# One joint real-and-imaginary DFT matmul for q and for k, with mirrored frequencies copied by ScalarE

## The diff under test

q and k are each transformed by one matmul against a matrix FC of 128 columns. Columns 0 to 67 give real parts (64 to 67 those of frequencies that have no imaginary part), and columns 68 to 127 the imaginary parts that go with rows 4 to 63. Twelve frequencies (two patches, six each) are not in FC: each is the mirror of one that is, and ScalarE copies it to rows 96 to 107, the imaginary part with the opposite sign. ScalarE evacuates each of the two results in four activations (real, imaginary, mirrored real, mirrored imaginary), eight in all instead of four. v still has a real and an imaginary matmul. All spectra stand on 108 rows (NR) instead of 80, with unused rows zero in the inverse matrices. The products with v and the cross spectra have two buffers instead of four. Three small operations of the layernorm (variance to its scaled form with epsilon, and a Newton step) move from VectorE to GpSimd, where they become four. The constant matrices are put into the new order of rows at the start, by small loads and small VectorE operations.

```diff
+NR = 108
+MIR, SRC = 96, 32
+NIM = 64
+ROWS = []
+for a_ in range(2):
+
+    ROWS += [(0 + 2 * a_, a_, 0, 4, 2, 0), (64 + 2 * a_, a_, 0, 4, 2, 4),
+             (4 + 14 * a_, a_, 0, 1, 8, 1), (12 + 14 * a_, a_, 0, 1, 6, 2),
+             (44 + 10 * a_, a_, 6, 1, 2, 2), (46 + 10 * a_, a_, 0, 1, 8, 3),
+             (SRC + 6 * a_, a_, 1, 1, 3, 0), (SRC + 3 + 6 * a_, a_, 1, 1, 3, 4)]
+    ROWS += [(MIR + 6 * a_ + 3 * h_ + i_, a_, 7 - i_, 1, 1, 4 * h_) for h_ in range(2) for i_ in range(3)]
...
+        has_im = cols[:, 37:38]
...
-        dft_bank = (2, 3, 0, 1, 2, 3)
+        dft_bank = (0, 1, 2, 3)
...
-                            pe.wait_ge(ft_done, b * EMPTIED + out_(n - 1, t - 1, 2 + q) + 1)
+                            pe.wait_ge(ft_done, b * EMPTIED + out_(n - 1, t - 1, q) + 1)
...
-                    for k in range(6):
-
-                        if k in (2, 3) and t >= 3:
-                            pe.wait_ge(ft_done, b * EMPTIED + tout(n, t, k - 1) + 1)
-                        if k >= 4:
-                            pe.wait_ge(ft_done, b * EMPTIED + out_(n, t, k - 4) + 1)
-                        mm(psum[0:NF2, dft_bank[k], 0:SBN], (FR, FI)[k % 2][:, :],
-                           hdw[:, t % 4, :, (k // 2) * E:(k // 2) * E + E],
+
+                    for k, (matrix, part) in enumerate(((FC, 0), (FC, 1), (FR, 2), (FI, 2))):
+
+                        if k < 2 and t >= 3:
+                            pe.wait_ge(ft_done, b * EMPTIED + tout(n, t, k + 1) + 1)
+                        cols_ = 128 if k < 2 else NR
+                        mm(psum[0:cols_, dft_bank[k], 0:SBN], matrix[:, :], hdw[:, t % 4, :, part * E:part * E + E],
                            start=True, stop=True).then_inc(dft_done, 1)
...
                 def rstds(n, t):
-                    act.wait_ge(var_done, b * 2 * NSB + 2 * n + 2)
+                    act.wait_ge(veps_done, b * NSB + n + 1)
                     if t >= 1:
-                        act.wait_ge(lr_dve, b * 2 * NSB + 2 * n)
-                    fn(lnst[:, 2, :], lnst[:, 1, :], ACT.Ln).then_inc(lr_act, 1)
+                        act.wait_ge(lr_pool, b * 3 * NSB + 3 * n)
+                    fn(lnst[:, 2, :], lnst[:, 1, :], ACT.Ln, scale=-2.0).then_inc(lr_act, 1)
                     act.wait_ge(lr_act, b * 3 * NSB + 3 * n + 1)
                     fn(lnst[:, 3, :], lnst[:, 2, :], ACT.Exp, scale=-0.5).then_inc(lr_act, 1)
...
-                def spectrum(n, t):
-                    if t >= 2:
+                def spectrum(n, t, c):
+                    if t >= 2 and c == 0:
                         act.wait_ge(prod_done, b * NSB + n - 1)
-                    for c in range(4):
-                        act.wait_ge(dft_done, b * USES + use(n, t, c) + 1)
-                        fn(spec[:, t % 2, c, :], psum[0:NF2, dft_bank[c], 0:SBN], ACT.Copy).then_inc(ft_done, 1)
+                    act.wait_ge(dft_done, b * USES + use(n, t, c) + 1)
+                    z = psum[:, dft_bank[c], 0:SBN]
+                    re, im = spec[:, t % 2, 2 * c, :], spec[:, t % 2, 2 * c + 1, :]
+                    fn(re[0:MIR], z[0:MIR], ACT.Copy)
+                    fn(im[0:NIM], z[NIM:128], ACT.Copy, scale=has_im[NIM:128])
+
+                    fn(re[MIR:NR], z[SRC:SRC + NR - MIR], ACT.Copy)
+                    fn(im[MIR:NR], z[NIM + SRC:NIM + SRC + NR - MIR], ACT.Copy, scale=-1.0).then_inc(ft_done, 1)
...
+                pool.wait_ge(ln_ready, b + 1)
+
+                def variance_eps(n, t):
+                    if t >= 1:
+                        pool.wait_ge(lr_pool, b * 3 * NSB + 3 * n)
+                    pool.wait_ge(var_done, b * NSB + n + 1)
+                    pool.sem_inc(pool_go, 1)
+                    nc.gpsimd.tensor_scalar(lnst[:, 1, :], lnst[:, 0, :], -0.5 / E, -0.5e-5, ALU.mult,
+                                            ALU.add).then_inc(veps_done, 1)
+
+                def newton(n, t):
+
+                    if t >= 1:
+                        pool.wait_ge(cat_done, b * NSB + n)
+                    pool.wait_ge(lr_act, b * 3 * NSB + 3 * n + 3)
+                    pool.sem_inc(pool_go, 1)
+                    tt(lnst[:, 5, :], lnst[:, 4, :], lnst[:, 1, :], ALU.mult).then_inc(lr_pool, 1)
+                    pool.wait_ge(lr_pool, b * 3 * NSB + 3 * n + 1)
+                    pool.sem_inc(pool_go, 1)
+                    nc.gpsimd.tensor_scalar(lnst[:, 5, :], lnst[:, 5, :], 1.5, None, ALU.add).then_inc(lr_pool, 1)
+                    pool.wait_ge(lr_pool, b * 3 * NSB + 3 * n + 2)
+                    pool.sem_inc(pool_go, 1)
+                    tt(lnst[:, 7, :], lnst[:, 5, :], lnst[:, 3, :], ALU.mult).then_inc(lr_pool, 1)
+
+                def layer1(m, s, g):
+                    if s >= 3:
+                        newton(m - 3, s - 3)
+                    if 2 <= s < NSB + 2:
+                        variance_eps(m - 2, s - 2)
+
+                bodies(pool, layer1, NSB, 3, LBODY)
...
+            def frequencies(dst, c0, src, a, ky, step, n, kx):
+                f = NF * a + 5 * ky + kx
+                v.tensor_scalar(dst[:, c0:c0 + n], src[:, f:f + 5 * step * (n - 1) + 1:5 * step], -SCALE, None, ALU.mult)
+
+            for row, a_, ky, step, n_, kx in ROWS:
+                frequencies(FR, row, fr_in, a_, ky, step, n_, kx)
+                frequencies(FI, row, fi_in, a_, ky, step, n_, kx)
+                if row < MIR:
+                    frequencies(FC, row, fr_in, a_, ky, step, n_, kx)
+                if 4 <= row < NIM:
+                    frequencies(FC, NIM + row, fi_in, a_, ky, step, n_, kx)
...
                 def v_times_param(n, t):
-                    if t >= 4:
-                        dve.wait_ge(outs_done, b * NSB + n - 3)
-                    for c in (4, 5):
+                    if t >= 2:
+                        dve.wait_ge(outs_done, b * NSB + n - 1)
+                    for c in (2, 3):
                         dve.wait_ge(dft_done, b * USES + use(n, t, c) + 1)
-                        v.tensor_tensor(vspec[:, t % 4, c - 4, :].rearrange("p (b e) -> p b e", e=E),
-                                        psum[0:NF2, dft_bank[c], 0:SBN].rearrange("p (b e) -> p b e", e=E),
-                                        param[:, :].unsqueeze(1).to_broadcast([NF2, BLK, E]),
+                        v.tensor_tensor(vspec[:, t % 2, c - 2, :].rearrange("p (b e) -> p b e", e=E),
+                                        psum[0:NR, dft_bank[c], 0:SBN].rearrange("p (b e) -> p b e", e=E),
+                                        param[:, :].unsqueeze(1).to_broadcast([NR, BLK, E]),
                                         ALU.mult).then_inc(vft_done, 1)
...
                 def variances(n, t):
                     dve.wait_ge(dsq_done, b * 3 * NSB + 3 * n + 3)
+                    if t >= 1:
+                        dve.wait_ge(veps_done, b * NSB + n)
                     v.tensor_reduce(lnst[:, 0, :], devsq.rearrange("p j b e -> p (j b) e"), AX.X,
                                     ALU.add).then_inc(var_done, 1)
-                    dve.wait_ge(var_done, b * 2 * NSB + 2 * n + 1)
-                    v.tensor_scalar(lnst[:, 1, :], lnst[:, 0, :], 1.0 / E, 1e-5, ALU.mult,
-                                    ALU.add).then_inc(var_done, 1)
 
                 def normalised(n, t):
-                    dve.wait_ge(lr_act, b * 3 * NSB + 3 * n + 3)
-                    v.scalar_tensor_tensor(lnst[:, 5, :], lnst[:, 4, :], -0.5, lnst[:, 1, :],
-                                           ALU.mult, ALU.mult).then_inc(lr_dve, 1)
-                    dve.wait_ge(lr_dve, b * 2 * NSB + 2 * n + 1)
-                    v.scalar_tensor_tensor(lnst[:, 7, :], lnst[:, 5, :], 1.5, lnst[:, 3, :],
-                                           ALU.add, ALU.mult).then_inc(lr_dve, 1)
-                    dve.wait_ge(lr_dve, b * 2 * NSB + 2 * n + 2)
+                    dve.wait_ge(lr_pool, b * 3 * NSB + 3 * n + 3)
```

More of the change, by code:

```diff
@@ L66, in build @@
         WORK = 12612
-        AREA = 46200
+        AREA = 45400
         arena = sb("arena", [128, AREA])
@@ L97, in build @@
         WB = sb("WB", [128, 2, E4])
-        param = sb("param", [NF2, E])
+        param = sb("param", [NR, E])
         WP = sb("WP", [128, 3, C])
[L100 to L103, removed]
+        FC = sb("FC", [128, 128])
+        FR = sb("FR", [128, NR])
+        FI = sb("FI", [128, NR])
+        GR = sb("GR", [NR, 128])
+        GI = sb("GI", [NR, 128])
         hring = work[:, 0:HR * 260].rearrange("p (r w) -> p r w", w=260)
@@ L141, in build @@
         hdw = carve(128, 4 * BLK * E4).rearrange("p (k b n) -> p k b n", k=4, b=BLK)
-        spec = carve(NF2, 2 * 4 * SBN).rearrange("p (k a n) -> p k a n", k=2, a=4)
-        vspec = carve(NF2, 4 * 2 * SBN).rearrange("p (k a n) -> p k a n", k=4, a=2)
-        over = carve(NF2, 6 * SBN).rearrange("p (a n) -> p a n", a=6)
+        spec = carve(NR, 2 * 4 * SBN).rearrange("p (k a n) -> p k a n", k=2, a=4)
+        vspec = carve(NR, 2 * 2 * SBN).rearrange("p (k a n) -> p k a n", k=2, a=2)
```

(109 more changed lines are left out.)

## What the kernel has to compute

```python
# layer 1 (x is normalised by groups first, and the result is added to x)
hidden = jnp.einsum('bchw,oc->bohw', x, w_hidden)          # 64 -> 304 channels
hdw = lax.conv_general_dilated(hidden, w_dw, ..., feature_group_count=E4)   # 3 x 3
q, k, v, v_value = jnp.split(hdw, 4, axis=1)
qf = jnp.fft.rfft2(_patch(q))
kf = jnp.fft.rfft2(_patch(k))
vf = _replace_denormals(jnp.fft.rfft2(_patch(v)) * fft_param)
qk = _replace_denormals(qf * kf)
qka, v_a, v_p = jnp.abs(qk), jnp.abs(vf), phase of vf
qkp = phase of qf - phase of kf      # after _replace_denormals
out1 = irfft2(v_a * exp(i qkp)); out2 = irfft2(qka * exp(i v_p)); out3 = irfft2(qka * exp(i qkp))
out1, out2, out3 = layernorms over the 76 channels
cat = jnp.concatenate([v_value * out1, v_value * out2, v_value * out3], axis=1)
return jnp.einsum('bchw,oc->bohw', cat, w_proj)
```

## Where the time went without the edit

| | |
|---|---|
| time, median of three | 27163.17 us (27160.27 to 27168.4) |
| profiled execution | 27167.3 us, span 27165.5 us |
| TensorE matmul, busy | 25201.5 us (93%) |
| VectorE, busy | 24012.8 us (88%) |
| ScalarE, busy | 18651.0 us (69%) |
| GpSimd, busy | 1396.3 us (5%) |
| mean granted TensorE clock | 0.966 |

### One profiled run, no edit

One profiled execution on the slowest core, in us unless ns is written; L12 is line 12 of the kernel. 1 busy time (PEld: TensorE's weight loads), 2 busy tenths in 40 slices (PEclk: granted clock), 3 DMA queues, 4 the chain that ended last, 5 costly groups with the idle time before them and its releaser, 6 DMA issues.

```text
span 27165.5 us, 392186 instructions
## 1 busy us (share of the span) xinstructions
PE 25201.5 (93%) x108858; PEld 15962.0 (59%) x108858; DVE 24012.8 (88%) x43712; ACT 18651.0 (69%) x32088; POOL 1396.3 (5%) x1028
## 2 busy tenths in 40 slices
PE   6799997999979999799997999979999799997999
PEld 2466644666446664566645666456664566645666
DVE  6799987999879998799987999879998799987999
ACT  3577766777667776677766777667776677766776
POOL 0100001000010001100011000110001100011000
PEclk9899998999989999899998999989999899998999
DMA  2222212222122221322213222132221322113221
GB/s 50 73 48 49 48 33 76 50 48 50 29 75 49 48 49 28 77 48 49 48 27 81 48 49 48 23 81 49 48 48 26 84 49 48 44 25 84 49 48 45
DMA packets 1187602, 1379.58 MB, mean 51 GB/s; under 512 B 52202, under 2 KB 1120342, under 8 KB 1120982
## 3 DMA queue, kind: packets, MB, share of 16 engines
q1 hardware_dynamic: 1187159, 1374.72, 21.4%
HBM read 1104.11 MB, written 270.34 MB: 51 GB/s over the span
## 4 chain that ended last, share of the span: by engine, by line
issue 84%; PE 10%; POOL 2%; SPq 1%; DMA 1%; ACT 1%; DVE 0%; POOLq 0%; ACTq 0%; DVEq 0%
PE psum L671 3%; POOL arena L967 2%; PE psum L688 1%; PE psum L672 1%; SPq L414 1%; PE psum L628 1%; PE psum L718 1%; PE psum L650 1%; PE psum L651 1%; PE psum L709 1%; DMA arena<-in_x 1%; SPq L423 1%; PE psum L676 1%; ACT arena L817 0%; POOL arena L976 0%
## 5 line engine op out<-in xcount | busy, mean ns | idle before, releaser
L671 PE MATMUL psum<-WA,arena 128*128 128x304 f32 x24576 | 7073.0, 424 | 239.8 <-ACT arena L850 239.8
L671 PEld LDWEIGHTS psum<-WA,arena 128*128 128x128 f32 x24576 | 4594.2, 190 | 2113.6 <-issue 628.8
L1156 DVE SCALAR_TENSOR_TENSOR arena<-arena,tap_w 128x512 f32<-128x512 f32 x4096 | 3094.9, 756 | 145.4
L850 ACT ACTIVATE arena<-arena,cols 64x2048 f32<-64x2048 f32 (+1 forms) x768 | 3072.5, 4002 | 158.3 <-DVE arena L1242 133.8
L885 ACT ACTIVATE arena<-arena 80x1216 f32<-80x1216 f32 x1024 | 1246.7, 1218 | 2232.9 <-DVE arena L1252 2232.5
L672 PE MATMUL psum<-WB,arena 128*128 128x304 f32 x8192 | 2766.1, 419 | 0.0
L899 ACT ACTIVATE arena<-arena 128x304 f32<-128x304 f32 x3072 | 1402.7, 457 | 1697.0 <-DVE arena L1333 1697.0
L1252 DVE SCALAR_TENSOR_TENSOR arena<-arena 80x1216 f32<-80x1216 f32 (+1 forms) x2048 | 2165.3, 1096 | 2.4 <-ACT arena L867 2.4
L688 PE MATMUL psum<-arena,FR 128*80 128x304 f32 x6144 | 2126.7, 427 | 16.3 <-ACT arena L860 15.1
L766 ACT ACTIVATE arena<-psum,cols 64x512 f32<-64x512 f32 (+1 forms) x3312 | 2078.2, 649 | 32.2
L650 PE MATMUL psum<-arena,GR 80*128 80x304 f32 x6144 | 2090.5, 422 | 0.0
(11 more groups left out here) (162 smaller groups left out, 42244.5 us busy)
## 6 DMA issues: line engine op xcount, KB each, us to landing
arena<-x_scratch SPq DMA_DIRECT2D x1016, 512.0 KB, 7.7
arena<-in_x SPq DMA_DIRECT2D x804, 512.0 KB, 6.4
x_scratch<-arena SPq DMA_DIRECT2D x256, 512.0 KB, 9.2
arena<-x_scratch SPq DMA_DIRECT2D x512, 256.0 KB, 3.9
out<-arena SPq DMA_DIRECT2D x512, 256.0 KB, 9.1
arena<-band_scratch SPq DMA_DIRECT2D x8, 1344.0 KB, 5.8
arena<-x_scratch SPq DMA_DIRECT2D x8, 448.0 KB, 4.7
band_scratch<-arena SPq DMA_DIRECT2D x1, 1344.0 KB, 4.8
```

The source lines that it names most:

```text
L671: mm(o, pixels(q, slice(0, 128), 0, dx), WA[:, dx, :], start=(dx == 0), stop=False)
L850: i = fn(ynorm[p0:p1, k, a, w0:w0 + W, :], xraw[p0:p1, a].rearrange("p r w -> p w r"), ACT.Identity, bias=shift[p0:p1], scale=cols[p0:p1, ...
L1156: i = v.scalar_tensor_tensor(o, rows, tap_w[:, k:k + 1], o, ALU.mult, ALU.add)
```

## On the chip

Slower: a run takes 0.66% more time than it did.

The changed kernel takes 27344.61 us (median of 4 runs, 27331.38 to 27349.46), the kernel before 27163.08 us: a ratio of 1.0066, 95% interval 1.0048 to 1.0083. It is slower by 0.66%, 181 us. Of this, the first matmul of layer 0 (L571 before, L603 after) starts at 312.8 us instead of 281.7 us, so the setup takes 31 us; the other 150 us, over 1,024 steps of layer 1, are 0.15 us a step.

What follows compares the result with a forecast made beforehand. VectorE was to become layer 1's limit at about 18.1 us, plus 0.15 us from ScalarE: 18.25 us a step. Saving 0.62 us over 1,024 steps, 635 us, less 15 us setup, takes 27163 to about 26540 us (26320 to 26860).

Steps and rivals of the forecast that it cites:

- ScalarE's term: Layer 1: four more evacuations at 0.33 us each, 1.33 us a step; estimated 0.15 us on average reaches VectorE.
- slack of 1.04 us: ScalarE's wait ahead of the squares, in a layer 1 step with a normalising activation, 1.04 us.
- dearer copies: Layer 1 on ScalarE: copies costing over 0.33 us each would give the upper end of the range, 26860 us.
- TensorE's term: Layer 1: six transforms become four, two matmuls fewer take 1.02 us off a step, to 17.85 us.
- VectorE's term: Layer 1: three small operations, 0.51 us, go to GpSimd; VectorE needs about 18.1 us and becomes the limit.
- Spectra of 108 rows instead of 80: Layer 1: wider spectra cost VectorE nothing, since its time goes by the elements of a row.
- GpSimd, the rival named: Layer 1: late GpSimd chain makes VectorE wait 0.9 us a step, loss about 300 us, 27460 us; slower overall 0.07.
- The setup: At the start: roughly 90 small operations at 0.17 us give back 15 us.

## Looking back

### Why the prediction was wrong

The prediction was 26540 us, between 26320 and 26860 us, and faster; the kernel became slower by 0.66%, at 27344.61 us.

**The main cause.** The change turns four evacuations per step into eight, and these eight no longer overlap on ScalarE. Before, the four copies took 1.21 us up to the next activation; after, the eight take 3.62 us, 2.41 us more. With eight copies of the same sizes that all read and write from partition 0 (which leaves the imaginary parts and the mirrored frequencies of q and k out of the output), they overlapped, took 2.62 us, and the kernel took 26289.18 us: 1055 us less than the changed kernel, and 3.2% less than the kernel before. That run fixes the cause: of the 3.62 us, 1.00 us is overlap lost because neighbours start at different partitions (rows 0 to 95 in place; 64 to 127 put on 0 to 63; 32 to 43 put on 96 to 107; 96 to 107 in place). This microsecond stands on a chain that runs from engine to engine: copies and square root on ScalarE, spectra and guard on VectorE, squares and evacuation on ScalarE, transposes and inverse transforms on TensorE, deviations on VectorE, and copies again. The waits of the changed kernel between 1500 and 3500 us show its links: VectorE waits 102.2 us in 106 steps for the square root, and TensorE 101.3 us in 105 steps for the evacuation. The whole microsecond therefore comes into the step: 1055/1024 = 1.03 us.

**The step that failed: ScalarE's term.** The prediction priced four more copies at 0.33 us each, 1.33 us, by four that stood in a row before, all from partition 0, and let its slack of 1.04 us swallow most of that, so that 0.15 us was left on top of what the other engines needed. It named dearer copies only as a way to the upper end of its range, not to a slower kernel. Where all eight copies start at partition 0 its price is nearly right: the four more cost 2.62 - 1.21 = 1.41 us, and 2000 us hold 112 steps, 17.86 us each. In the change as it stands they cost 2.41 us, and the step is 19.00 us: 1.1 us more in place of 0.15 us. The spacing of equal neighbours is not that of unequal ones. Two activations of one kind (equal start partitions) overlap by 0.1 us, and none of these eight is followed by one of its kind. When q and k alternated, so that equal copies stood side by side, the pairs overlapped, the eight took 3.13 us, and the kernel took 26949.23 us, 395 us less for the same work. The price of 2.41 us is beyond the slack of 1.04 us.

A second sign stands in the changed kernel's own trace. The normalising activation (L881) on 64 rows comes once on rows 0 to 63 and once, a step later, on rows 64 to 127. The timeline of ScalarE has both, each with the activation behind it, which is on 128 rows:

```profile
2603.50 4.02 ACT L881 ACTIVATE arena<-arena,cols 64x2048 f32<-64x2048 f32 x1
2607.43 0.44 ACT L923 ACTIVATE arena<-arena 128x304 f32<-128x304 f32 x1
...
2622.63 4.01 ACT L881 ACTIVATE arena<-arena,cols 64x2048 f32<-64x2048 f32 x1
2626.67 0.46 ACT L923 ACTIVATE arena<-arena 128x304 f32<-128x304 f32 x1
```

On rows 0 to 63 the next activation starts 0.09 us before the end (2607.52 against 2607.43); on rows 64 to 127 it starts 0.03 us behind it (2626.64 against 2626.67). The number of rows is the same; the start differs.

Rows of layer 0 in the changed kernel separate reading from writing. There an activation on 128 rows (L802) is followed by six on 64 rows (L797), which read either half of the rows and write to either half. The first and the second of these seven, and then the fifth and the sixth:

```profile
742.46 0.69 ACT L802 ACTIVATE arena<-psum,cols 128x512 f32<-128x512 f32 x1 [3.10 <-PE psum L587]
743.16 0.68 ACT L797 ACTIVATE arena<-psum,cols 64x512 f32<-64x512 f32 x1
...
745.25 0.68 ACT L797 ACTIVATE arena<-psum,cols 64x512 f32<-64x512 f32 x1
745.84 0.67 ACT L797 ACTIVATE arena<-psum,cols 64x512 f32<-64x512 f32 x1
```

The first two both read from partition 0, but one writes from 0 and the other from 64: the second starts 0.01 us behind the end of the first (743.15 against 743.16). The third and the fourth both write from 0, but read from 64 and from 0: no overlap either (743.85 + 0.69 = 744.54, the next starts at 744.55). The fifth and the sixth both read and write from 64, and overlap by 0.09 us (745.93 against 745.84). So both starts count. The kernel before has the same rows in its layer 0 (702.76 + 0.69 = 703.45 for the first, and the second starts at 703.46), so the dearer spacing could have been read ahead of the prediction.

The Trainium skill, page "ScalarE: Activation LUTs", section "What ACT_TABLE_LOAD costs", says that back-to-back activations overlap by about 93 ns and that a scale or bias taken from memory adds about 93 ns. This trace agrees with the second (0.51 against 0.41 us for the copy with such a scale), and with the first only where neighbours start at the same partitions; where they do not, the overlap measured here is none.

**TensorE's term was right.** Two matmuls fewer were to take 1.02 us off a step, to 17.85 us. Where the copies were cheap (all from partition 0) the step was 2000/112 = 17.86 us, with TensorE's matmuls busy 1991.83 of 2000 us. In the changed kernel this gain is lost again as the wait of about 1 us in every step for ScalarE's evacuation of the convolution.

**VectorE's term was too high.** Its need was put at 18.1 us, from 18.61 us less the 0.51 us of the three operations that moved to GpSimd. This left in an idle time of 0.15 us a step ahead of the product with v (15.8 us in 106 steps), which went away, and the gaps around the three operations, about 0.1 us. With all copies from partition 0 VectorE needed at most 17.86 - 0.28 = 17.58 us (it waited 24.6 us for GpSimd and 6.7 us ahead of its first reductions, in 112 steps); where the rest of the difference, some 0.25 us, lies was not traced. So with copies at the price assumed the kernel would have been faster than forecast; the wrong sign comes from ScalarE alone. Spectra of 108 rows instead of 80 cost VectorE nothing, as said: 1417 against 1413 ns for the operation on four spectra that guards against denormals.

**GpSimd, the rival named, was not the cause.** The prediction's strongest way to a slower kernel was that GpSimd's chain of small layernorm operations would make VectorE wait 0.9 us in every step. It made it wait 0.22 us a step, and with the three operations back on VectorE the kernel took 27437.08 us, 92 us more. Only with the square root moved ahead of the copies (27181.54 us) did GpSimd's wait grow to 0.86 us, and that was the copies' delay, passed on.

**The buffers.** The change also leaves the products with v and the cross spectra two buffers instead of four. This was not tested by itself. With all copies from partition 0 there were two as well, and the step was 17.86 us; and in the changed kernel no wait of VectorE ahead of the product with v stands among those from 1500 to 3500 us.

**The mirrored frequencies.** Without their four copies the kernel took 26172.37 us, 1172 us less than with them. As they are written here, they cost more than the 1.02 us a step, about 1044 us, that the two matmuls bring. The setup took 31 us more, where 15 us had been forecast.

### What to carry to other kernels

Price an added instruction by a row with the same neighbours, not by the mean spacing of a uniform run: on ScalarE a row of evacuations from one start partition ran at 0.30 us each, the same sizes from changing partitions at 0.42 us (a copy with a scale from memory took 0.1 us more in both). Where partitions must change, put activations with equal start partitions side by side; that order alone was worth 395 us here. ScalarE, busy for 1490.24 of 2000 us in the kernel before, still came to set the step, so follow the chain from engine to engine before its idle time is counted as slack.

### What was not expected of the hardware

- Successive activations with nothing to wait for overlapped by 0.1 us if they read from the same start partition and wrote to the same one, from one bank or two, with the same number of rows or another, and not at all if either start differed (0.30 against 0.42 us between starts of copies of 304 elements).
- One pair does not fit, and why is open. In the changed kernel the first evacuation of the convolution (L891) started 0.03 us behind the end of the squares of v's spectra (L918; 2628.14 + 0.69 = 2628.83 against 2628.86), though both start at partition 0. With all copies from partition 0 the same pair overlapped by 0.09 us (2606.71 + 0.69 = 2607.40 against 2607.31).
- A copy of 12 rows took as long as one of 96: 413 against 410 ns.
- On GpSimd, four operations on 128 x 12 elements took 199, 411, 547 and 213 ns, where VectorE's three had taken 174, 159 and 172 ns.
